# Four-buffer gathers, overlapped counts, and regrouped attribute adds in a four-layer graph kernel

**Trace summary.** How to read it: one execution, slowest core, us unless ns; L and a number is a source line. 1 busy time by engine, 2 the same in 40 slices (tenths; PEclk the granted TensorE clock), 3 DMA queues, 4 the chain that set the end, 5 groups by cost and what they waited for, 6 DMA issues and landing times.

```text
span 6021.8 us, 92929 instructions
## 1 busy us (share of the span) xinstructions
PE 4429.3 (74%) x21349; PEld 3173.1 (53%) x21349; DVE 4165.1 (69%) x12399; ACT 2452.7 (41%) x5057; POOL 3804.2 (63%) x7599
## 2 busy tenths in 40 slices
PE   2332288887666679999999999999997888777300
PEld 2232277775655646666666666666664444656300
DVE  4550056665555579999999999999993444555477
ACT  0000067775111135555555555555552112544366
POOL 4624467777888867766666666666667775555544
PEclk6555599998677689999999999999998999999755
DMA  5736566665444433333232233223221222444587
GB/s 207 256 135 193 144 140 165 163 164 110 82 81 81 76 93 108 103 104 99 101 106 100 99 103 104 99 100 106 100 91 60 78 78 78 100 97 92 132 305 288
DMA packets 425847, 740.77 MB, mean 123 GB/s; under 512 B 107103, under 2 KB 215402, under 8 KB 400618
## 3 DMA queue, kind: packets, MB, share of 16 engines
q1 hardware_dynamic: 270698, 546.97, 27.0%
q0 software_dynamic: 140800, 101.79, 12.0%
q10 hardware_dynamic: 14208, 90.47, 3.9%
HBM read 418.18 MB, written 320.82 MB: 123 GB/s over the span
## 4 chain that ended last, share of the span: by engine, by line
POOL 19%; DVE 17%; PE 9%; issue 8%; DMA 8%; ACT 2%; POOLq 1%; DVEq 1%; SPq 0%; ACTq 0%
PE yB L1538 7%; DVE big L1155 6%; POOL x L705 4%; DMA x<-fd,uniq 4%; DVE stq L1122 3%; DVE vb L1165 3%; POOL fb L701 2%; POOL fa L701 2%; DMA fb<-x,dst_x 2%; DMA row<-x 2%; POOL py L805 1%; ACT big L1532 1%; POOL py L804 1%; POOL py L803 1%; DVE t L1137 1%
## 5 line engine op out<-in xcount | busy, mean ns | idle before, releaser
L705 POOL DMA_INDIRECT agg<-fd,uniq x400 | 643.4, 1608 | 230.3 <-issue 136.0
L1538 PE MATMUL yB<-big,w 128*128 128x512 f32 x1568 | 736.2, 592 | 0.0
L705 POOL DMA_INDIRECT attr<-ag,uniq x200 | 330.6, 1653 | 307.6 <-issue 202.2
L705 POOL DMA_INDIRECT x<-fd,uniq x200 | 314.9, 1574 | 270.8 <-DMA x<-fd,uniq 169.8
L1472 ACT CAST xh<-bk 128x512 fp32r<-128x512 f32 x196 | 114.7, 585 | 822.2 <-PE bk L1570 822.2
L1538 PE MATMUL bk<-fc,big 128*128 128x128 f32 x3200 | 388.5, 281 | 49.6 <-ACT fd L1515 44.3
L1538 PE MATMUL yA<-agT,w1a 96*128 96x512 f32 x784 | 418.9, 615 | 0.7 <-issue 0.7
L1538 PEld LDWEIGHTS yB<-big,w 128*128 128x128 f32 x1568 | 295.7, 189 | 222.5 <-issue 188.2
L1538 PEld LDWEIGHTS bk<-fc,big 128*128 128x128 f32 x3200 | 373.5, 195 | 68.8 <-issue 53.1
L1155 DVE TENSOR_TENSOR big<-big,att_b 128x512 f32<-128x512 f32 x392 | 408.2, 1082 | 0.3 <-ACT att_b L1480 0.3
L1538 PEld LDWEIGHTS bk<-w4s,prod 128*128 128x128 f32 x3136 | 381.3, 192 | 22.7 <-ACT prod L1486 5.3
(11 more groups left out here) (258 smaller groups left out, 12686.3 us busy)
## 6 DMA issues: line engine op xcount, KB each, us to landing
agg<-row ACTq DMA_DIRECT2D x49, 1024.0 KB, 6.5
agg<-row SPq DMA_DIRECT2D x49, 1024.0 KB
fa<-in_x_dram SPq DMA_DIRECT2D x196, 256.0 KB, 2.6
fb<-agg SPq DMA_DIRECT2D x196, 256.0 KB, 2.9
fc<-agg SPq DMA_DIRECT2D x196, 256.0 KB, 3.4
x<-fe SPq DMA_DIRECT2D x196, 256.0 KB, 2.0
out_dram<-big SPq DMA_DIRECT2D x49, 1024.0 KB, 4.8
va<-ends SPq DMA_DIRECT2D x150, 256.0 KB, 3.6
```

Of the source, the lines that this page charges most:

```text
L705: nc.gpsimd.indirect_dma_start(tab, bass.IndirectOffsetOnAxis(unique(tr.t, j, v), 0), tiles[j], None, compute_op=ALU.add).then_inc(done, 16)
L1538: return nc.tensor.matmul(o, l, r, start=(k == 0), stop=(k == n - 1))
```

**Old kernel.**

| What | Number |
|---|---|
| Median of three executions | 5996.48 us |
| The profiled execution's own time | 6023.56 us |
| Its span in the profile | 6021.8 us |
| PE / DVE / GpSimd / ScalarE busy | 74% / 69% / 63% / 41% |
| Gathers of `x` issued by GpSimd | about 50 to 352 us |
| First adds to `attr` | from about 445 us |
| Adds of layer 0 and the rest of `attr` | to about 1450 us |
| Gathers and adds of layer 1 | to about 2140 us |
| Data moved | 740.77 MB, mean 123 GB/s |

**Reference program.**

```python
# layer 0: eight weight matrices mixed by edge type
msg = sum_b (x[src] @ W[b]) * comp[etype][:, b]; msg = msg * norm
x = layernorm(x + relu(segment_sum(msg, dst) + bias))
# layer 1: weighted rows
x = layernorm(x + segment_sum(edge_weight * x[src], dst) @ W.T + b)
# layer 2: for every node; agg is the mean of edge_attr (96 wide) over the edges with this src
h = relu(concat([x, agg]) @ W1 + b1) @ W2 + b2
h = h * sigmoid(h @ Wa + ba)
x = layernorm(x + relu(concat([x, h]) @ W3 + b3) @ W4 + b4)
# layer 3: attention over edges
att = sigmoid(relu(relu((x[src] - x[dst]) @ W1 + b1) @ W2 + b2))
x = layernorm(x + segment_sum(att / segment_sum(att, src)[src] * x[src], dst))
```

**Change tried.**

- Gathers of `x` alternate over the two halves of `fa` and of `fb`.
- The counts are placed ahead of the weight set-up on TensorE; weight loads go from the queue of SyncE to that of ScalarE; the bias row is loaded once and copied 15 times by ScalarE. In the counts DVE makes the comparisons of a group before the row numbers of the one before.
- `agg0` is filled during the gathers, `attr` in the first layer-0 groups with four fills per group, and `agg1` from group 14 with two per group.
- The stage of early attribute adds is gone. From layer-0 group 14 there is one pair of attribute adds per group (36 pairs), and the other 64 pairs are spread over the 50 groups of layer 1.
- In the node stage ScalarE scales `va` and normalizes `x2s`; DVE's four scale-and-add operations become one addition.

```diff
-EARLY = G // 2
-FILL_WITH = G // 4
+ATTR_FROM = 14
+ATTR_FILLS = 4
+def attr_pairs(second, t):
+    in_first = G - ATTR_FROM
+    in_second = 2 * G - in_first
+    if second:
+        pairs = range(in_first + t * in_second // G, in_first + (t + 1) * in_second // G)
+    else:
+        pairs = range(t - ATTR_FROM, t - ATTR_FROM + 1)
+    return [(Turn(n // 4, n // 2 % 2), n % 2) for n in pairs if n >= 0]
+        def source_slot(t):
+            pair = t // 2
+            return (fa, fb)[pair % 2], q0x[pair % 2], Turn(pair // 2, t % 2)
...
 # SyncE, layer 0
+                for n in range(ATTR_FILLS * tr.t, min(ATTR_FILLS * (tr.t + 1), FILL_TURNS + 1)):
+                    fill_part(sp, attr, zeros, AW, n, s_filla)
+                if tr.t >= ATTR_FROM:
+                    for n in range(2 * (tr.t - ATTR_FROM), min(2 * (tr.t - ATTR_FROM + 1), FILL_TURNS + 1)):
+                        fill_part(sp, agg1, row1_flat, D, n, s_fill1)
...
 # GpSimd
-            def sources_0(st):
-                tr = st.tile(0)
-                tr.again(pool, q0["x_out"], 16)
-                tr.again(pool, q0["x_in"], 64)
-                gather(x, src_x, tr, rows4(fa, tr.s), q0["x_in"][tr.s])
+            for t in range(G):
+                tile, q, tr = source_slot(t)
+                tr.again(pool, q["x_out"], 16)
+                tr.again(pool, q["x_in"], 64)
+                gather(x, src_x, Turn(t // 2, t % 2), rows4(tile, tr.s), q["x_in"][tr.s])
             q0["rows"].all(pool)
-            pool.wait_ge(s_filla, 16 * (FILL_TURNS + 1))
+            pool.wait_ge(s_fill0, 16 * (FILL_TURNS + 1))
-            for tr in early_turns():
-                add_attr(tr, 0)
-                add_attr(tr, 1)
 # layer 0
                 add(agg0, tr, 1, rows4(fd, tr.s), q1["added"][tr.s])
-                add_attr(late_turn(tr.t), tr.t % 2)
+                if tr.t == ATTR_FROM:
+                    pool.wait_ge(s_filla, 16 * (FILL_TURNS + 1))
+                for attr_tr, pair in attr_pairs(False, tr.t):
+                    add_attr(attr_tr, pair)
 # layer 1
                     add(agg1, tr, 1, rows4(fd, tr.s), q2["added"][tr.s])
+                    for attr_tr, pair in attr_pairs(True, tr.t):
+                        add_attr(attr_tr, pair)
...
 # node stage, DVE
-                    before.now(dve, qn["scales"])
+                    tr.now(dve, qn["va_scaled"])
                     tr.again(dve, qn["x2"])
-                    for j in range(J):
-                        last = nc.vector.scalar_tensor_tensor(vb[:, tr.s, j, :], va[:, tr.s, j, :], nry[:, before.s, 0, j:j + 1],
-                                                              fc[:, tr.s, j, :], ALU.mult, ALU.add)
+                    nc.vector.tensor_tensor(vb[:, tr.s, :, :], va[:, tr.s, :, :], fc[:, tr.s, :, :], ALU.add).then_inc(qn["v1"][tr.s], 1)
...
-                    for j in range(J):
-                        last = nc.vector.tensor_scalar(x2s[:, tr.s, j, :], vb[:, tr.s, j, :], nmean[:, before.s, 1, j:j + 1],
-                                                       nry[:, before.s, 1, j:j + 1], ALU.subtract, ALU.mult)
 # node stage, ScalarE, between zpart and fe
+                tr = st.tile(2)
+                if tr:
+                    before.now(act, qn["scales"])
+                    for j in range(J):
+                        last = nc.scalar.activation(va[:, tr.s, j, :], va[:, tr.s, j, :], ACT.Copy, scale=nry[:, before.s, 0, j:j + 1])
+                    last.then_inc(qn["va_scaled"][tr.s], 1)
+                tr = st.tile(1)
+                if tr:
+                    before.now(act, qn["scales"])
+                    tr.again(act, qn["x2T_ps"])
+                    tr.again(act, qn["x2b"])
+                    for j in range(J):
+                        last = nc.scalar.activation(x2s[:, tr.s, j, :], vb[:, tr.s, j, :], ACT.Identity,
+                                                    bias=nbias[:, before.s, 0, j:j + 1], scale=nry[:, before.s, 1, j:j + 1])
+                    last.then_inc(qn["x2"][tr.s], 1)
```

More of the change, by code:

```diff
@@ L166, in written_out, with attr_starts @@
         step(Step(count, n))
[L169 to L176, removed]
+def attr_pairs(second, t):
[6 more added lines that the diff above has]
+    return [(Turn(n // 4, n // 2 % 2), n % 2) for n in pairs if n >= 0]
+def attr_starts(second, t):
+    if not 0 <= t < G:
+        return []
+    return [tr for tr, pair in attr_pairs(second, t) if pair == 0]
 class Steps:
@@ L441, in gnn_kernel, with fill_part @@
                                                                  big1[:, :, :].rearrange("p k f -> p (k f)")) for a in range(2)]
+        def fill_part(eng, tab, tile, w, t, done):
+            if t == FILL_TURNS:
+                fill_rest(eng, tab, tile, w, done)
+            else:
+                fill_turn(eng, tab, tile, w, t, done)
         row0_flat = row0[:, :, :].rearrange("p j f -> p (j f)")
@@ L479, in gnn_kernel @@
                    " stats scales",
[L480 removed]
+                   {"agT_ps": "other_ps", "x3_out": "rows_saved", "va_scaled": "sum", "x2T_low": "turned_low", "zsum": "rows", "zpart": "turned_more", "scaled": "hot", "x2T_ps": "turned_ps", "x2T": "turned", "h1_ps": "hidden_ps", "h1": "hidden", "z_ps": "logit_ps",
                     "attn": "attention", "v0": "residual_0", "x2": "normed", "attr_in": "attr_loaded"})
@@ L519, in _ @@
             sp.dma_start(nrm[0:EP, :], edge_weight1.rearrange("(p c) o -> p (c o)", p=EP)).then_inc(s_e, 16)
[L520 to L539, removed]
             sp.wait_ge(s_zero, 1)
@@ L555, in _ @@
             sp.wait_ge(s_ends, 16)
[L557 to L561, removed]
+            for t in range(G):
+                tile, q, tr = source_slot(t)
+                tr.now(sp, q["x_in"], 64)
+                sp.dma_start(xsrc[t, :, :], flat(tile, tr.s)).then_inc(q["x_out"][tr.s], 16)
             def attr_loads(tr):
@@ L567, in attr_loads, with edges_1 @@
                 sp.dma_start(at[0:EP, tr.s, :, 0:A], edge_rows(edge_attr, tr.t)).then_inc(q1["attr_in"][tr.s], 16)
+            for q in q0x:
+                q["x_out"].all(sp, 16)
+            sp.wait_ge(s_dup, 1)
             sp.wait_ge(s_at, 2)
-            for tr in early_turns():
[L571 to L576, removed]
+            def edges_1(tr):
                 tr.again(sp, q1["xT_ps"])
@@ L580, in edges_1 @@
                 ends_of(tr, type_b, ENDS_TYPE, q1["types_in"])
-                if tr.t % 2 == 0:
-                    attr_loads(late_turn(tr.t))
+                for attr_tr in attr_starts(False, tr.t + 1):
+                    attr_loads(attr_tr)
                 tr.again(sp, q1["dst_eq"])
                 ends_of(tr, dst_b, ENDS_DST, q1["ends_in"])
[L585 to L588, removed]
+                for n in range(ATTR_FILLS * tr.t, min(ATTR_FILLS * (tr.t + 1), FILL_TURNS + 1)):
[3 more added lines that the diff above has]
+                        fill_part(sp, agg1, row1_flat, D, n, s_fill1)
             assert FILL_TURNS == G - 1
             for t in range(G):
-                edges_1(Turn(t // 2, t % 2), "turn" if t < FILL_TURNS else "rest")
+                edges_1(Turn(t // 2, t % 2))
             q1["dst_eq"].all(sp)
+            for attr_tr in attr_starts(True, 0):
+                attr_loads(attr_tr)
             for i in range(G // 2):
@@ L597, in _ @@
                     tr = Turn(i, s)
+                    for attr_tr in attr_starts(True, tr.t + 1):
+                        attr_loads(attr_tr)
                     tr.again(sp, q2["dst_eq"])
@@ L807, in batch @@
                 steps.close()
-                g.tensor_tensor(bias, pnm[:], y[:, 2, :], ALU.mult).then_inc(qn["scales"][idx.s], 1)
+                g.tensor_tensor(bias, pnm[:], y[:, 1:3, :], ALU.mult).then_inc(qn["scales"][idx.s], 1)
             POOL_STEPS = 24
@@ L968, in edges_0 @@
                     meta_slot(tr, q0)
[L969 to L979, removed]
                 tr = st.tile(0)
@@ L993, in edges_0 @@
                     last.then_inc(q0["low"][tr.s], 1)
+                tr = st.tile(-1)
+                if tr:
+                    stp = Steps(dve, c1s, tr, 2)
+                    tr.now(dve, q0["earlier"])
+                    tr.before(dve, q0["rows"])
+                    stp.step(nc.vector.tensor_tensor(dd[:], dummy[:], meta[:, bass.ds(tr.t * J, J), 0:2], ALU.subtract))
+                    stp.step(nc.vector.scalar_tensor_tensor(nf[:], bk[0][:, 0:2 * J].rearrange("p (j v) -> p j v", v=2),
+                                                            1.0, dd[:], ALU.min, ALU.mult))
+                    stp.close()
+                    nc.vector.tensor_tensor(uniq[:, bass.ds(tr.t * J, J), :], nf[:], meta[:, bass.ds(tr.t * J, J), 0:2], ALU.add).then_inc(q0["rows"][tr.s], 1)
             nc.vector.tensor_copy(lowerb[:], lower[:])
@@ L1063, in edges_1 @@
                     weighted(tr, 1)
-                    if tr.t % 2 == 0:
-                        source_equal(late_turn(tr.t))
```

(141 more changed lines are left out.)

56 lines of the change are left out of this document (16 added, 40 removed).

**After the run.** New time over old: 0.9453, so faster.

The changed kernel takes 5667.56 us (median of four executions, 5662.94 to 5671.93) against 5998.6 us before: a ratio of 0.9453, 95% interval 0.9432 to 0.9474, or 331 us less. The profiled executions have spans of 5670.2 and 6021.8 us, 351.6 apart.

| Stretch, from the starts of GpSimd's instructions | Before, us | After, us | Difference |
|---|---|---|---|
| start to the first add | 440.4 | 301.8 | -138.6 |
| stage of early attribute adds | 350.5 | none | -350.5 |
| layer 0, from its first add | 680.0 | 622.2 | -57.8 |
| layer 1, from its first gather | 666.3 | 950.0 | +283.7 |
| node stage, from its first statistics | 2436.9 | 2344.7 | -92.1 |

A forecast was written before the change was run, and what follows sets the result against it. Counts were taken to bound the start, GpSimd's transfers plus waits layer 1, and TensorE, busy 1750 of 1800 us, the node stage. Sum: 5996 - 410 + 35 + 145 - 20 = 5746 us, range 5650 to 5880.

The forecast's parts named there:

- the price of layer 1: Layer 1: 2.56 attribute adds more per group, 16 us per group instead of 13.05, +145 us over 50 groups.
- start of layer 0's adds: Before layer 0: early attribute adds gone, counts and gathers together from the start; adds start near 370 us, 410 us earlier.
- layer 0: Layer 0: +25 us for four fills each in the first 14 groups, +10 for the other table's doubled fills.
- node stage: Node stage: about 1.6 us per tile off DVE, some 3.3 us more for ScalarE; a gain of 20 us taken.
- 5 us per group: Counts at the start: 5 us per group instead of 7.4, done near 320 us.
- 50 us for weight set-up and first products: Between the end of the counts near 320 us and layer 0's first adds near 370 us: 50 us.
- the rest waits: Layer 1: four gathers and four adds take 10.5 us of GpSimd's 13.05 us per group; the remainder is waiting.
- the forecast's 1.1: Layer 1: waits take up part of each attribute add, which then costs 145/128 = 1.1 us.
- The four fills per group: Layer 0's first 14 groups: 0.78 MB fills on the queue bringing their rows; 14.5 us per group instead of 13, +25 us.
- 66 us in all: Node stage: TensorE's only wait on DVE, 0.34 us per tile, limits the gain over 196 tiles to 66 us.
- The path to a slower kernel: Node stage: loop through ScalarE, DVE and GpSimd takes 13.5 us per tile instead of 12.24, +247 us; slower had chance 0.05.

The follow-up runs named there:

- new start alone: Kernel before with four-buffer gathers, weight loads on ScalarE's queue, and counts ahead of weight set-up in their new order; fills, layers and node stage unchanged: 5850.98 us, ratio 0.9746.

**Why the total was forecast well and four of its terms were not.**

**The sum.** The forecast was 5746 us with 5650 to 5880 as range, and 5667.56 came, 78 us under it. That it held is partly luck: the price of layer 1 was 139 us too small, and three gains were together 244 us too small. The four terms, as forecast and as the two profiles have them: start of layer 0's adds -410 and -489.1 us; layer 0 +35 and -57.8; layer 1 +145 and +283.7; node stage -20 and -92.1.

**The main cause of the measured gain** is what it was said to be: layer 0's adds start at 302 us instead of 791. Of these 489 us, 350.5 are the stage of early attribute adds, 100 transfers at 3.5 us each; the other 138.6 come from counts that start sooner and go faster. With the old order inside the counts put back alone, the first add comes at 430.5 us, so 129 of the 139 us are that order. The forecast gave the counts 5 us per group; they take 4.76 ((265.1 - 31.9) / 49), and the first row numbers are there at 31.9 us instead of 64.7. With the whole new start alone in the old kernel the first add came 157 us sooner and the time fell by 156 us; layers 0 and 1 took back 35 us and the node stage happened to gain 55. The forecast's 50 us for weight set-up and first products was also too much: 37 us pass between the last row numbers (265.1) and the first add (301.8).

**Layer 1's price was halved.** The forecast said that four gathers and four adds make 10.5 us of a 13.05 us group and "the rest waits", so that 2.56 more adds would partly fit into waits: 16 us per group. This step failed. The rest was 0.30 us ahead of each of eight transfers, a part of their price: 8 x 0.30 are 2.4 of the 2.6 us. An add costs GpSimd 1.55 us and more plus 0.30, some 1.9 us, wherever it stands, and in layer 1 GpSimd is what ends last. In the changed trace the 128 attribute adds of layer 1 hold 219.5 us of busy time (1.71 each) and 75.0 us of idle time ahead of them (0.30 each, and 37 us more, of which 22 are waits for earlier attribute adds to land), while the gathers took 11 us less than before: 284 us, against 283.7 measured. Taking 72 of the 128 adds out of layer 1 shortened it by 163 us, 2.3 each, where the forecast's 1.1 would have given 82. The Trainium skill, page "DMA: Bandwidth & Descriptors", section "SWDGE vs HWDGE vs iDMA", says that GpSimd computes the descriptors of its DMAs in software; that GpSimd is busy for 1.55 us and more with each add agrees with that.

So the regrouping gives back most of what it takes: -350.5 - 57.8 + 283.7 = -125 us. Two runs of one series bear this out: the old kernel with the new start alone took 5850.98 us and the changed kernel with the old node stage 5710.47 us, 140.5 less. They differ by the regrouping of adds and fills alone, and their node stages are equally long (2382 and 2383 us). What it wins is that an attribute add costs 2.2 us among the transfers of layer 1 (283.7 / 128) instead of 3.5 in a stage of its own, where each pair waited for the one before to land (105.4 us in 25 waits, up to 9.4 us, and 61 us more that the profile puts down to no releaser).

Put on one after another, the new start gave 156 us and the regrouping 140.5; the edit of the node stage gave the last 43 (5710.47 to 5667.56, in series whose kernels before were 8 us apart).

**Layer 0 got shorter, not longer.** The four fills per group were forecast to slow the first 14 groups from 13 to 14.5 us (21 us by these rates, entered as 25). The first 15 groups take 11.8 us each ((478.7 - 301.8) / 15), at 355 GB/s in the busiest window of 50 us; the 264 GB/s that the start of the kernel before reached at most were no limit. The other 35 go at 12.7 us against 13.6. In the kernel before GpSimd waited 88.2 us in this layer for ScalarE's copy of the sums; in the changed one 9.9 us from 301 to 920 us. That DVE makes the attribute comparisons later in the group fits, but no run separates it.

**The node stage's bound was wrong.** The forecast took TensorE's busy 1750 of 1800 us as its work, and let the 0.34 us per tile that it waits for DVE stand as the most that could be won, 66 us in all. The stage won 92. This step failed in its reading of the wait: a matmul that nothing holds back starts 0.24 us before the record of the one before it ends, so the idle time that the profile shows leaves out the first 0.24 us of each delay. From the start of the products ahead of `yB` to the first matmul into `yB` TensorE took 2.28 us in the kernel before (mean of 25 tiles from 3900 to 4200 us) and 1.70 in the changed one (51 tiles from 2600 to 3200 us). These 0.58 us are 0.34 plus 0.24, and the rest of the tile is 9.98 us in both; for 196 such tiles that is 114 us, where the forecast had 66 as the most. What made DVE late is a collision. A 1.6 us addition of GpSimd runs beside DVE's operations with two SBUF inputs and stretches them by about 1.0 us per tile. Where it falls decides the tile: on the multiplications that TensorE waits for, 12.24 us; on the sum of `va` and `fc`, 11.90 us; in an idle gap, 11.7 us. With that addition cut to 4 of 512 columns and no work taken from DVE, the stage took 2334 us, against 2345 in the changed kernel and 2383 with only the node stage put back; the same cut in the kernel before gave 2335 instead of 2437. So the moved work as such was not needed for the gain: it made DVE wait for ScalarE at the moment when GpSimd adds, which put the collision where it costs nothing. With only the node stage put back the addition falls on the sum, and the stage is still 54 of the 92 us shorter than before. The kernel before begins its node stage in the same way. At 2625 us GpSimd reaches its addition 0.06 us after the multiplications have begun, where it was 0.69 us a tile earlier, and from then on the slower pattern stays. Why it comes to that there, and not in the kernels with the changed start, was not settled.

**The path to a slower kernel** (a loop of scales, scaling, sum and statistics longer than a tile) did not come about: ScalarE's scaling takes 1.26 us, and although DVE idles 2.2 us per tile ahead of its sum, TensorE is busy for all 1400 us from 2600 to 4000 us, in tiles of 11.7 us.

**What to carry to other kernels.**

Divide the idle time of a group of transfers by its count before calling it slack: if it is the same in every group of rows, it belongs to the transfer, and more transfers lengthen the stage in full. Idle time in front of a pipelined matmul is less than its delay; measure the delay from start to start, against a tile in which nothing waits. A collision between two engines shows as one instruction having two durations in different stretches of a trace; find it before moving work, since shifting or shrinking the other engine's instruction may be all that is needed. When work is spread over a pipeline, check how soon its buffers must come back: with one side pair per group layer 0 took 622 us, with two 1110 us.

**What the runs showed of the hardware.**

- GpSimd's indirect adds of 128 rows of 512 bytes follow each other in 1.86 us (1.55 busy, 0.30 gap) and its gathers in 1.25 us (0.95 and 0.30) at the quickest; in layer 1 the means of the busy time were 1.58 and 1.03 us before and 1.61 and 0.97 after, with the same gap.
- DVE operations with two SBUF operands, beside an addition on GpSimd: 128x512 multiplications went from 680 to 1183 ns, 128x128 sums from 344 to 599 ns, each a mean over one pattern of the node stage; the addition itself took 1.28 us in an idle gap of DVE and 1.56 or 1.70 beside them.
- Fills and loads of rows on SyncE's queue, together with GpSimd's adds, moved 355 GB/s from 300 to 350 us, where no 50 us window in the start of the kernel before had more than 264.
- One and the same node stage runs in two steady patterns, 11.90 and 12.24 us per tile, and can go from one to the other in the middle of an execution.
- A matmul of 128x512 that waited for nothing began 0.24 us before the record of the products ahead of it ended; the delay of 0.58 us per tile showed as 0.34 us of idle time.
